# A four-layer graph network on one core: rows of layers two and four made inside the loops of layers one and three, and y of the bilinear update by contiguous matmuls on two row halves of the array

### What does this kernel compute?

```python
# layers 0, 2, 3: gather f[src], weight by a small MLP of edge attributes, sum by dst, map
x = layernorm(x + L0(x))        # L0: sc + alpha * conv, segment mean, alpha from conv
x = layernorm(x + L1(x))        # below
x = layernorm(x + L2(x))        # L2: cos(angle) * sc + sin(angle) * conv, angle from conv
x = layernorm(x + L3(x))        # L3: si + 0.5 * conv
# L1, the update of a node from its aggregate a0, a1
u0 = einsum('nu,nv,uvw->nw', xs, a0, Wu_ss) + einsum('nui,nvi,uvw->nw', xv, a1, Wu_vv) + xs @ Lu_s
u1 = einsum('nu,nvi,uvw->nwi', xs, a1, Wu_sv) + einsum('nui,nv,uvw->nwi', xv, a0, Wu_vs) + ...
```

### Which lines change?

Rows of the first 20 blocks (EARLY = NB - U) of the next layer are made inside the loops of layers 0 and 2, four and five blocks after the edges of the block; `publish` after those layers is one round, of the last five blocks. `publish` for layer 2, after layer 1, keeps its 25 blocks. Layer 3 normalises inside its loop too and stores its output by block. The order of VectorE at the end of a block is the one of the last hunk of `block_edges`. In `bilinear`, the two halves of 64 features stand side by side in one tile, are transposed at once, and the four matmuls of y read contiguous weights at rows 0 to 63 and 64 to 127 in turn.

```diff
+EARLY = NB - U
 def publish(l):
-    with sp.Fori(0, NB // U) as u:
+    n, pb, sb_ = bodies(l)            # n = NB // U for l in (0, 2), else 1
...
 # ScalarE, start of a block
+if l == 0 and early(b, 5):
+    own(b - 5, early(b, 4))
+if l != 3 and early(b, 4 if l == 0 else 5):
+    turned(b - (4 if l == 0 else 5))
 transposed(b - 1)
+if l == 2 and early(b, 3):
+    sine(b - 3)
+if since(b, 3) if l == 3 else early(b, 3 if l == 0 else 4):
+    root(b - (4 if l == 2 else 3))
+if since(b, 3):
+    nc.scalar.activation(small[:, 15, 4:5], blk_id[:, 0:1], FC[l]["act"])
...
 # TensorE, end of a block
 mm(ps_node[:, 0:wagg], zeros_bf[:, 0:P], zeros_bf[:, 0:wagg], start=False, stop=True).then_inc(asem["agg_closed"], 1)
+if l != 3 and early(b, lag):
+    rows(b - lag)
 convolved(b - 1)
...
+def rows(c):
+    pe.wait_ge(lsem["xT"], c + (lb + 1))
+    if l == 0:
+        o = banks[7][:, 0:3 * D]
+        mm(o, xsT[:, 0, 0:P], wnode[:, 0:3, :], start=True, stop=False)
+        mm(o[:, 2 * D:2 * D + S], xsT[0:V, 0, P:2 * P], wnode2[:, 2, 0:S], start=False, stop=True)
+        o = ps_win[:, CW:CW + 2 * D]
+        mm(o, xsT[:, 0, 0:P], wnode[:, 3:KW, :], start=True, stop=False)
+        mm(o..., xsT[0:V, 0, P:2 * P], wnode2[:, 3:KW, P:D], ...).then_inc(lsem["out_ps"], 1)
+    else:
+        o = banks[7][:, 0:2 * D].rearrange("p (j c) -> p j c", j=2)
+        mm(o[:, :, 0:P], xsT[:, 0, 0:P], wa[l + 1][:, :, :], start=True, stop=True)
+        mm(o[:, :, P:D], xsT[0:V, 0, P:2 * P], wb[l + 1][:, :, :], ...).then_inc(lsem["out_ps"], 1)
...
 # VectorE, end of a block
-if l != 2 and first == 2:
-    update(b - 2)
+if l != 3 and early(b, 4 if l == 0 else 5):
+    published(b - (4 if l == 0 else 5))
+if since(b, 3) if l == 3 else early(b, 3 if l == 0 else 4):
+    normalised(b - (4 if l == 2 else 3))
+if l == 2:
+    if early(b, 3):
+        gated(b - 3)
+        variance(b - 3)
+    if early(b, 2):
+        angle(b - 2)
+elif since(b, 2):
+    update(b - 2, l == 3 or early(b, 2))       # True: variance(b - 2) behind it
 if l == 0:
     ranked(b)
...
+def published(c):
+    dve.wait_ge(lsem["out_ps"], c + (lb + 1))
+    ...
+    if l == 0:
+        v.tensor_scalar(row_next[:, 0:3 * D], banks[7][:, 0:3 * D], 1.0, None, ALU.mult).then_inc(lsem["row"], 1)
+        return
+    v.tensor_scalar(row_out[:, 0, 0:D], banks[7][:, 0:D], av[:, ds(c, 1)], None, ALU.mult)
+    v.scalar_tensor_tensor(x, banks[7][:, D:2 * D].unsqueeze(1), av[:, ds(c, 1)], x, ALU.mult, ALU.add)...
+def normalised(c):
+    # reciprocal of the root; xs = (x - mean) * rstd; x = xs: three operations, each waits for the one before
+def variance(c):
+    # five small operations on stats; two waits
+def gated(c):
+    # four small operations, x += cos * self, x += sin * conv, each waits; bn_stats
+def angle(c):
+    # eight small operations, each waits for the one before
...
 # bilinear, halves(b)
-for h in range(2):
-    last = tr(banks[0][:, P * h:P * h + P], xs[:, h, 0:P], ident[:, :])
-last.then_inc(z["axT_ps"], 1)
+tr(banks[0][:, 0:P], xs[:, 0, 0:P], ident[:, :]).then_inc(z["axT_ps"], 1)
...
-for c in range(4):
-    h, wt = (1, wu_sv) if c < 2 else (0, wu_vs)
-    cols = wt[:, :].rearrange("u (r w) -> u w r", w=V)[:, 16 * (c % 2):16 * (c % 2) + 16, :]
-    last = mm(banks[4 + c][:, :], xsT[0:S, 0, P * h:P * h + P], cols, start=True, stop=True)
+for c in (0, 2, 1, 3):
+    h = S if c < 2 else 0
+    last = mm(banks[4 + c][:, :], xsT[h:h + S, 0, 0:P], wu_y[h:h + S, 512 * (c % 2):512 * (c % 2) + 512],
+              start=True, stop=True)
```

More of the change, by code:

```diff
@@ L192, in gnn_kernel @@
         tt = agg_in[:, 0:2048]
+        wu_raw = gathered[:, :, :, :].rearrange("p h j c -> p (h j c)")[:, 0:V * V]
         srci = conv_all[:, :, :].rearrange("p k c -> p (k c)")[:, 1024:1024 + TA].bitcast(I32)
@@ L321, in gnn_kernel @@
         psem = {n: sem("p_" + n) for n in ("xs", "xT_ps", "xT", "out_ps", "row", "row2", "back")}
+        lsem = {n: sem("l_" + n) for n in ("xs", "xT_ps", "xT", "own_ps", "own", "out_ps", "row", "row2", "stored",
+                                           "ang_in", "ang_out", "var_in", "var_out")}
+        ln_own = sem("ln_own")
         psem["stored"] = [sem(f"p_stored{k}") for k in range(U)]
@@ L347, in rounds @@
             body(0, True)
-            with eng.Fori(1, n) as u:
-                body(u, False)
+            if not isinstance(n, int) or n > 1:
+                with eng.Fori(1, n) as u:
+                    body(u, False)
         credits = []
@@ L385, in gnn_kernel, with blocks, since, early @@
         chunks = {l: (128, 128, 128, 65 if l == 0 else 64) for l in FC}
[L387 to L391, removed]
+        def blocks(eng, body):
+            for b in range(U + 1):
+                body(b)
+            with eng.Fori(U + 1, NB - 3) as b:
+                body(b)
+            for b in range(NB - 3, NB):
+                body(b)
+        def since(b, k):
+            return not isinstance(b, int) or b >= k
+        def early(b, lag):
+            return not isinstance(b, int) or 0 <= b - lag < EARLY
+        def bodies(l):
+            return (NB // U if l in (0, 2) else 1), (0, NB, NB + U, 2 * NB + U)[l], (0, U, U + 1, 2 * U + 1)[l]
         @block.sync
@@ L411, in publish, with body @@
             def publish(l):
-                with sp.Fori(0, NB // U) as u:
+                n, pb, sb_ = bodies(l)
+                def body(u, first):
                     for k in range(U):
-                        sp.wait_ge(psem["row"], NB * l + u * U + k + 1 + U)
+                        g = u * U + k + (0 if n > 1 else EARLY)
+                        sp.wait_ge(psem["row"], pb + u * U + k + 1 + U)
                         sp.sem_inc(go, 1)
@@ L467, in _, with store, block_edges @@
                     np_ = passes(sp)
-                    with sp.Fori(0, NB) as b:
+                    lag = 5 if l == 0 else 6
+                    def store(c):
+                        if l == 3:
+                            sp.wait_ge(final, c + 1)
+                            sp.sem_inc(go, 1)
+                            sp.dma_start(out[ds(c * P, P), :],
+                                         x_all[:, ds(c, 1), :].rearrange("p o d -> p (o d)")).then_inc(out_done, 16)
+                            return
+                        sp.wait_ge(lsem["row"], c + (EARLY * (l // 2) + 1))
+                        sp.sem_inc(go, 1)
+                        if l == 0:
+                            sp.wait_ge(lsem["row2"], c + 1)
+                            sp.sem_inc(go, 1)
+                        sp.dma_start(table[l + 1][ds(c * P, P), :], row_next if l == 0 else row_out[:, 0, :])\
+                            .then_inc(lsem["stored"], 16)
+                    def block_edges(b):
                         n = table_reg(sp, 0, b, MAXB)
@@ L478, in _ @@
                                     attributes(g0 + i, group, a)
+                        if l == 3:
+                            if since(b, 4):
+                                store(b - 4)
+                        elif early(b, lag):
+                            store(b - lag)
+                    blocks(sp, block_edges)
                     total = (table_reg(sp, 1, NB - 1, MAXB) + table_reg(sp, 0, NB - 1, MAXB)) * np_
@@ L505, in _ @@
                     barrier(sp, "sp")
-            sp.wait_ge(final, NB)
-            sp.dma_start(out.rearrange("(b p) d -> p b d", p=P), x_all[:, :, :]).then_inc(out_done, 16)
-            sp.wait_ge(out_done, 16)
+            for c in range(NB - 4, NB):
+                store(c)
+            sp.wait_ge(out_done, 16 * NB)
         @block.gpsimd
@@ L783, in block_edges @@
                             .then_inc(asem["agg_out"], 1)
-                        if first > 0:
+                        if since(b, 1):
                             convolved(b - 1)
-                    blocks(act, 1, block_edges)
+                        if l == 0 and early(b, 4):
+                            act.wait_ge(lsem["out_ps"], b - 4 + 1)
+                            if since(b, 5):
+                                act.wait_ge(lsem["stored"], (b - 4) * 16)
+                            nc.scalar.activation(row_next[:, 3 * D:KW * D], ps_win[:, CW:CW + 2 * D], ACT.Copy)\
+                                .then_inc(lsem["row2"], 1)
+                    blocks(act, block_edges)
                     transposed(NB - 1)
@@ L882, in publish, with body @@
                 q = psem
-                with pe.Fori(0, NB // U) as u:
+                n, pb, sb_ = bodies(l)
+                def body(u, first):
                     for k in range(U):
@@ L1006, in block_edges @@
                         mm(ps_node[:, 0:wagg], zeros_bf[:, 0:P], zeros_bf[:, 0:wagg], start=True, stop=False)
-                        if first > 0:
+                        if since(b, 1):
+                            pe.wait_ge(nsem["conv"], past + b)
+                        if l == 0 and early(b, 5):
+                            own(b - 5)
```

(87 more changed lines are left out.)

226 lines of the change are left out of this document (147 added, 79 removed).

### What did one profiled run look like?

The page is one execution under the profiler, slowest core; times in us unless marked ns, Lnnn a source line. Parts: engine busy times, 40 slices in busy tenths (PEclk is TensorE's granted clock), DMA queues, the critical chain, the costliest instruction groups (busy, mean ns, idle before and its releaser), DMA issues.

```text
span 5548.6 us, 112409 instructions
## 1 busy us (share of the span) xinstructions
PE 4315.9 (78%) x22963; PEld 2606.3 (47%) x22964; DVE 2945.6 (53%) x7492; ACT 1854.5 (33%) x6067; POOL 3417.3 (62%) x3399
## 2 busy tenths in 40 slices
PE   3888888877666666588888887878787688888887
PEld 2444444444545544456666653333333344444454
DVE  5566666653434333277777774444444544444444
ACT  1333333332222222133333442333333223344343
POOL 0777777735777777532323234777777547777776
PEclk8888988888787787788888887898989879999999
DMA  2222222222222222233223212222222222222222
GB/s 73 72 70 71 72 71 71 72 79 86 79 80 79 80 79 80 83 91 86 82 85 86 81 51 54 69 69 69 69 69 69 52 53 70 70 70 70 70 70 73
DMA packets 317015, 405.67 MB, mean 73 GB/s; under 512 B 124600, under 2 KB 227752, under 8 KB 316856
## 3 DMA queue, kind: packets, MB, share of 16 engines
q0 software_dynamic: 156288, 267.35, 18.3%
q1 hardware_dynamic: 155158, 135.00, 9.2%
q10 hardware_dynamic: 5538, 3.00, 0.3%
HBM read 319.26 MB, written 85.77 MB: 73 GB/s over the span
## 4 chain that ended last, share of the span: by engine, by line
POOL 17%; issue 16%; PE 14%; DMA 6%; DVE 3%; ACT 1%; SPq 1%; POOLq 1%; DVEq 0%; ACTq 0%
POOL gathered L582 16%; PE ps L1098 3%; PE ps L1080 3%; DMA idx_slot<-in_src_t 3%; DMA gathered<-msgs 3%; PE ps L1113 2%; PE ps L1068 2%; DVE attr L1343 1%; PE ps L908 1%; ACT ebuf L831 1%; PE ps L909 0%; PE ps L962 0%; SPq L435 0%; PE ps L930 0%; PE ps L889 0%
## 5 line engine op out<-in xcount | busy, mean ns | idle before, releaser
L582 POOL DMA_INDIRECT gathered<-table,idx_slot x2448 | 2334.5, 954 | 1055.9 <-issue 1042.8
L771 ACT ACTIVATE ebuf<-ps,mask_k 128x96 f32<-128x96 f32 (+1 forms) x3030 | 750.4, 339 | 1059.8 <-PE ps L955 1043.9
L564 POOL DMA_INDIRECT msgs<-gathered,idx_slot x808 | 787.7, 975 | 363.4 <-issue 176.6
L962 PE MATMUL ps<-ebuf 128*128 128x448 f32 (+1 forms) x1512 | 806.7, 618 | 198.2 <-DVE ebuf L1495 85.8
L1519 DVE TENSOR_TENSOR ebuf<-ps,gathered 128x256 f32<-128x256 f32 x606 | 257.3, 425 | 1148.1 <-POOLq L580 1050.8
L944 PE MATMUL ps<-w,hidT 64*128 64x192 f32 (+1 forms) x4872 | 727.9, 363 | 4.4 <-ACT hidT L697 4.4
L944 PEld LDWEIGHTS ps<-w,hidT 64*128 64x128 f32 (+1 forms) x4872 | 541.6, 198 | 346.6 <-issue 275.1
L955 PE MATMUL ps<-ebuf 128*32 128x320 f32 x4848 | 463.2, 455 | 266.1 <-DVE ebuf L1529 266.1
L1524 DVE TENSOR_TENSOR ebuf<-ps,gathered 128x384 f32<-128x384 f32 x1212 | 613.7, 548 | 0.0
L613 POOL TENSOR_TENSOR aggT<-x_all,conv_all 128x1024 f32 x75 | 162.7, 2194 | 677.4 <-DVE ebuf L1354 677.4
L936 PE MATMUL ps<-attr,w 128*128 128x256 f32 (+1 forms) x1224 | 526.1, 514 | 40.5 <-DMA attr<-in_a8T 17.2
(11 more groups left out here) (304 smaller groups left out, 5206.6 us busy)
## 6 DMA issues: line engine op xcount, KB each, us to landing
gathered<-msgs SPq DMA_DIRECT2D x244, 322.0 KB, 3.0
gathered<-table,idx_slot POOLq DMA_INDIRECT x2448
ebuf<-table SPq DMA_DIRECT2D x202, 75.0 KB, 2.0
msgs<-gathered,idx_slot POOLq DMA_INDIRECT x808, 2.4
table<-ebuf SPq DMA_DIRECT2D x25, 400.0 KB, 2.3
attr<-in_a16T SPq DMA_DIRECT2D x408, 16.0 KB
attr<-in_a8T SPq DMA_DIRECT2D x408, 8.0 KB
table<-row_out SPq DMA_DIRECT2D x75, 80.0 KB, 1.6
```

The lines of the kernel that those rows point to most:

```text
L564: pool.indirect_dma_start(msgs[:, :], bass.IndirectOffsetOnAxis(ap=idx_slot[:, s0:s0 + 1], axis=0), gathered[:, h, j, :], None).then_inc(q ...
L582: pool.indirect_dma_start(gathered[:, h, j, 0:D], None, table[l][:, :], bass.IndirectOffsetOnAxis(ap=idx_slot[:, h * BT + j:h * BT + j + 1 ...
L771: last = nc.scalar.activation(stage[:, a, c1:c1 + V * m].rearrange("p (m c) -> p m c", c=V), win_chunks[:, c0:c0 + step * (m - 1) + 1:step ...
L962: mm(ps_node[:, 0:wagg], s2[:, a, :], stage[:, a, 0:wagg], start=False, stop=False)\
```

### How fast was the old version?

| | |
|---|---|
| median of three timed runs | 5555.88 us (5555.42 to 5566.71) |
| the profiled execution | 5550.31 us, its span 5548.6 us |
| TensorE clock granted, mean of the span | 0.874 of full speed |
| busy | TensorE 4315.9 us (78%), GpSimd 3417.3 (62%), VectorE 2945.6 (53%), ScalarE 1854.5 (33%) |
| layer 0, from 90 to 1191 us | 816 indirect DMAs of GpSimd, TensorE 905.57 us busy |
| layer 2, from 3270 to 4390 us | 814 indirect DMAs, TensorE 884.69 us busy |
| layer 3, from 4500 to 5525 us | 816 indirect DMAs, TensorE 886.33 us busy |

### Faster or slower?

Slower: a run takes 1.6% more time than it did.

The kernel after the change takes 5649.71 us (median of four runs, 5639.08 to 5654.64); the kernel before, on the same chip, takes 5556.35 us (5555.42 to 5566.71). The ratio is 1.0158, with an interval of 1.0146 to 1.0171: slower by 1.6%. The profiled executions have spans of 5652.9 and 5548.6 us, so they differ by 104.3 us, and the mean granted clock is alike (0.876 and 0.874).

The account below looks back on a forecast made before the run. The prediction took GpSimd's indirect DMAs to set the time of layers 0, 2 and 3. 5556 less 204 gained plus 298 for longer VectorE pauses gave 5650 us; with a little overlap 5640, between 5540 and 5735.

Parts of the forecast that it names:

- GpSimd as the bound of layers 0, 2 and 3: Layers 0, 2 and 3: GpSimd's indirect DMAs, one every 1.25 us, set the time; 816 take 1020 us of a layer.
- the two shortened stages of row making: Two publish stages lose four fifths: some 67 of 92 us; of 110 us, some 47 for rows and 20 for gating.
- 13 us of the tail: Tail of layer 3: the change gives about 13 us there.
- The pause of layer 0: Block ends of layer 0: VectorE's pause becomes some 21.6 us, 9 over the limit; 20 blocks cost 180 us.
- the limit: Layers 0, 2 and 3: longest VectorE pause that four slots cover before GpSimd stops, taken as about 12.6 us.
- The pause of layer 2: Block ends of layer 2: VectorE's pause becomes some 18.5 us, 5.9 over the limit; 20 blocks cost 118 us.
- The bilinear update, 57 us: Bilinear update: shorter y ends before VectorE's first comparison is done, giving about 2.3 us in each of 25 blocks, some 57.
- 298: Layers 0 and 2: total us the longer VectorE pauses were predicted to cost, 180 in layer 0 and 118 in layer 2.
- The rival that the slots would cover the longer pauses: Layers 0 and 2: GpSimd hardly stops, most of 204 us stays, near 5370 us; chance of faster by over 0.2%: 0.25.

### Why the sum was right and two of its terms were wrong

The kernel became 1.6% slower because VectorE's pause at the end of a block in layers 0 and 2 grew beyond what four slots of gathered rows cover. In layer 0 it went from 12.4 to 22.1 us, and GpSimd, whose indirect DMAs set the time of the layer, stopped for 7.9 us at a block; in layer 2 the pause became 17 to 19 us in most blocks and the stop mostly 3.5 to 4.5 us. That cost most of the 167.3 and 78.7 us by which the two layers grew, more than the change gave. The number that shows it: VectorE's first work at the block's end was now to copy the finished row, for which it waited for TensorE, 139.7 us in all in layer 0 and 97.0 us in layer 2, 20 blocks each; with nothing but that copy moved to the back, the same work took 5443.65 us, 2.05% less than the kernel before, and the two layers' gathers became 135.4 and 66.0 us shorter than after the change.

Point by point:

- **GpSimd as the bound of layers 0, 2 and 3** (one gather every 1.25 us). Right: layer 3, where the pause stayed short, moved by 5.7 us only, and each lengthened pause elsewhere shows as idle time of GpSimd.
- **What the two shortened stages of row making give, 67 us each, and 13 us of the tail.** Right: 69.6, 67.6 and 15.1 us.
- **The pause of layer 0, 21.6 us and 9 over the limit, 180 us.** Right in mechanism: 22.1 us and a stop of 7.9. The layer grew by 167.3 us, but only 142.7 of them are stops behind such pauses; 12.1 are the stop at the last block and 12.5 are gathers that took longer, neither of which the prediction had. TensorE closed the block 3.8 us into the pause, its rows took 2.4 more, and VectorE waited 6.58 us for them, as the prediction had it.
- **The pause of layer 2, 18.5 us and 5.9 over the limit, 118 us.** The mechanism was right; the term was mis-sized. The pause was 17.2 us in most blocks, 17 blocks had it and not 20, and the limit was too low. The prediction put the limit at 12.6 us, just above the pause of 12.4 us that it had seen without a stop, though it also found that a slot is wanted again only after 15 us. With pauses of 10.0 and 12.7 us GpSimd did not stop, with 15.3 it stopped for 0.8, and with 18.5, made by added VectorE work in the kernel before, for 5.5; so four slots cover about 13.0 to 14.5 us. The layer grew by 78.7 us: 67.8 in stops behind the pauses, 8.2 in a stop at the last block and 2.7 in longer gathers.
- **The bilinear update, 57 us: "made shorter it ends before VectorE's first comparison is done, so it gives about 2.3 us in each of 25 blocks".** This step failed; it gave 0.4 us. The prediction took TensorE's start at the first comparison as a gain of the whole block. Its own row has two comparisons in 4.32 us, so the first was done at about 2641.1 us, only 1.2 us before y ended; and what is gained there is lost at the next ones. A comparison takes 2.2 us instead of 0.69 while GpSimd forms its products, which begin 3.3 to 3.5 us after y and end 15.5 us after it in both kernels. In the old kernel TensorE was busy with y during part of them; now it begins 1.0 us earlier, waits 4.04 us for the first comparison and 178.2 us in the stage where it had waited 83.7, and the last comparison ends 23.5 us after the start of y as before. The comparisons' mean rose from 1297 to 1475 ns, because more of them fall beside the products. With the new y alone the kernel before ran in the same time (ratio 1.0001, 0.999 to 1.0012); with GpSimd's products cut to 32 of 1024 columns, in one run each, the new y shortened the stage by 74.0 us (the granted clock was 0.96 against 0.88; it can account for little of this, as TensorE's other matmuls took only some 13 us less). So the gain is there and is hidden by the contention of VectorE and GpSimd. The Trainium skill's page "SBUF — State Buffer" (section "SBUF: two separate sides") says that a VectorE operation with two SBUF inputs and a GpSimd operation that reads SBUF hold a common pair of ports in turn, each for its whole instruction. The trace agrees: the comparison, which reads two SBUF tensors, takes 2.21 us beside a GpSimd operation of 2.18 us.

That the total came out within 10 us of the forecast is luck. The 57 us of the bilinear update did not come, and they cancel against 52 us (298 less 246) by which the two layers were charged too much. Those 52 us are a balance too: the pauses alone cost 210 us of the 298, and 36 us came from what the prediction did not name, the stops at the last block (20 us) and the longer gathers (15 us).

The rival that the slots would cover the longer pauses, so that the kernel would end near 5370 us, was wrong for this order of VectorE's work. It was nearly right for the other: with the copy last the pauses were about 15.3 and 12.7 us, and the kernel ended at 5443.65.

With the copy last, layer 0's gathers still took 32 us more than before the change: 14.9 us of small stops, 9.6 us of one stop at the last block and 7.4 us by which the gathers took longer. The stop at the last block comes from the store of the row, which SyncE issues ahead of the last load of gather indices and which waits for VectorE's copy; GpSimd goes on 2.9 us after that load. What stays open is how much a store that does not stand ahead of that load would give: no run moved it.

### What carries over to other kernels?

Work that is moved from a stage between loops into a loop costs nothing only if the engine that takes it returns in time: measure the longest pause that the ring of buffers covers, and compare each pause with it, not the busy share. Inside such a pause, order by readiness: what waits for another engine goes last, behind the work that needs nobody, so that the wait runs beside it. The same goes for a queue that issues in order: a store that waits holds the loads behind it. And before a step is shortened, look at what the engine behind it will meet when it starts earlier.

### What did the runs show of the hardware?

- VectorE's comparison of two SBUF tensors of 128x512 took 0.69 us alone and 2.2 us beside GpSimd's products of 128x1024.
- An indirect DMA of GpSimd takes 0.95 us of the engine, but 1.74 us where a chain of VectorE operations on two SBUF inputs of 128x1024 began, in the run that added such chains to the kernel before. In its trace every gather that started during one of these operations ended 0.81 to 0.85 us after the operation's end (338 gathers). The first one started early in its operation and so was held; the ones behind it started about 1.09 us into an operation of 1.22 us and still took 0.95. At layer 0's block ends one gather took 1.53 to 1.56 us in the kernel before and 1.54 to 2.26 us in the kernel after; it had started during the scan of the ranking (1.89 us) and ended 0.75 to 0.76 us after the scan. The Trainium skill's page "SBUF — State Buffer" (section "Who interferes with whom") says that a VectorE operation on two tensors (`tensor_tensor`) did not stall a DMA, and infers that it leaves free the port that GpSimd needs to issue one. The trace differs, and the measurement decides: here such an operation held the gather up, by 0.8 us where it took 1.74.
- y as four matmuls of 64 rows and 512 columns took 7.12 us with strided weights in one row half, and 1.99 us with contiguous weights in the two row halves in turn. No run separated the two causes.
